# Time mixing of a decoder kernel: differences, low halves of expert weights and x + y formed on TensorE

## The edit

The three differences become pairs of f32 products that add up in one PSUM bank: identity times the greater and minus identity (`less`) times the smaller, in halves of 128 x 512, over a ring of three banks. ScalarE reads them there into the exponentials. The low parts of the expert weights become identity (f32) times the raw weights and minus identity (bf16) times the high part, in six halves, and ScalarE rounds them out of PSUM to bf16. The sum x + y is started in PSUM by identity times x, and the turning back of y, now an ordinary product, adds to it. VectorE takes the moments from PSUM and makes an offset, and ScalarE normalizes out of PSUM. VectorE and GpSimd lose the operations that did this, and the order on TensorE and ScalarE gains the new ones. The lists of semaphore names are left out below.

```diff
@@ -1727,7 +1727,9 @@
         split_sb = lambda name, shape: [sb(f"{name}_{y}", shape, BF16) for y in ("hi", "lo")]
         pairs = lambda name, shape, dt=F32: [sb(f"{name}{i}", shape, dt) for i in range(2)]
         bank = lambda name, n=1: local.enter_context(nc.psum_tensor(f"te_{name}", [P, 512 * n], F32))
-        kv_ps, back_ps, xt_ps, r_ps = bank("kv_ps", 2), bank("back_ps", 2), bank("xt_ps", 2), bank("r_ps")
+        kv_ps, back_ps, xt_ps, r_ps, spare_ps = bank("kv_ps", 2), bank("back_ps", 2), bank("xt_ps", 2), bank("r_ps"), bank("spare_ps")
+        ring = (kv_ps[:, 0:512], kv_ps[:, 512:1024], spare_ps[:])
+        less, less_b = sb("less", [P, P]), sb("less_b", [P, P], BF16)
 
         KINDS = ("gate", "up", "down")
         raw, raw_router = [sb(f"raw_{y}", [P, KT * F]) for y in KINDS], sb("raw_router", [P, KT, EXPERTS])
@@ -1740,6 +1742,13 @@
         def raw_part(kind):
 
             return raw[kind][:].rearrange("p (t n) -> p t n", n=DM if kind == 2 else F)
+
+        z_half = lambda kind: DM if kind == 2 else F
+
+        def z_of(t, kind, c):
+
+            n = t.shape[1] // 2
+            return t[:, c * n:(c + 1) * n, :]
 
         w_rows, w, u, neg_u, neg_w, w_all = sb("w_rows", [KT, 2, P]), sb("w", [P, KT]), sb("u", [P, KT]), sb("neg_u", [P, KT]), sb("neg_w", [P, KT]), sb("w_all", [P, KT, L + 1])
         x4, c = pairs("x4", [P, NT, DM]), sb("c", [P, NT, DM])
@@ -1753,16 +1762,16 @@
         goal_i, token, no_token = pairs("goal_i", [P, 2, NT], I32), sb("token", [P, TILES], I32), sb("no_token", [P, TABLE], I32)
 
         bn, mv = sb("bn", [P, NT, 6]), sb("mv", [P, 4, NT])
...
         stored, x_loaded, sent, raw_in = [stored0, stored1], [x_loaded0, x_loaded1], [sent0, sent1], [gate_in, up_in, down_in]
@@ -1772,7 +1781,9 @@
         before, after = (lambda t: t[:, :, 0:L]), (lambda t: t[:, :, 1:L + 1])
         line = lambda t: t[:].rearrange("p t c -> p (t c)")
         tiles = lambda t, b: t[:, NT * b:NT * (b + 1)]
-        CONST_STEPS, ROUTE_STEPS, GOAL_STEPS = 7, 15, 5
+        CONST_STEPS, ROUTE_STEPS, GOAL_STEPS = 9, 15, 5
+        chunk = lambda t, c: t[:, 2 * c:2 * c + 2, :]
+        half = lambda ps: ps.rearrange("p (t c) -> p t c", c=L)
 
         @block.sync
         def _(sp):
@@ -1781,13 +1792,13 @@
                     sp.wait_ge(v_turned, b)
                 sp.dma_start(c[:], rows(ctx_rows, b)).then_inc(c_loaded, 16)
                 if b > 1:
-                    sp.wait_ge(x_done, b - 1)
+                    sp.wait_ge(x_read, b - 1)
                 sp.dma_start(x4[b % 2][:], rows(x_in, b)).then_inc(x_loaded[b % 2], 16)
 
             def load_weights(e):
                 for kind, name in enumerate(KINDS):
                     if e:
-                        sp.wait_ge(split_lo, 3 * (e - 1) + kind + 1)
+                        sp.wait_ge(low_done, 6 * (e - 1) + 2 * kind + 2)
                     sp.dma_start(raw_part(kind), a[f"L1_ffn_{name}_proj"][e].rearrange("(t p) n -> p t n", p=P)).then_inc(raw_in[kind], 16)
 
             def store(b):
@@ -1826,7 +1837,9 @@
             def turn_keys(b):
                 pe.wait_ge(x_loaded[b % 2], 16 * (b // 2 + 1))
                 if b:
-                    pe.wait_ge(v_done, b)
+                    pe.wait_ge(diff_read, 6 * b)
+                if b > 1:
+                    pe.wait_ge(split_lo, 6 * (b - 1))
                 turn(kv_ps, x4[b % 2], k_turned)
 
             def turn_values(b):
@@ -1834,13 +1847,54 @@
                 pe.wait_ge(k_done, b + 1)
                 turn(kv_ps, c, v_turned)
 
+            def differences(b):
+
+                pe.wait_ge(pp_done, b + 1)
+                if b == 0:
+                    pe.wait_ge(const_step, CONST_STEPS)
+                    pe.wait_ge(v_done, 1)
+                else:
+                    pe.wait_ge(v_done, b + 1)
+                n = 0
+                for more, less_one in ((after(pp), before(pp)), (after(key), after(pp)), (after(key), before(pp))):
+                    for c in range(2):
+                        if n > 2:
+                            pe.wait_ge(diff_read, 6 * b + n - 2)
+                        pe.matmul(half(ring[n % 3]), k.ident[:], chunk(more, c), start=True, stop=False, skip_group_check=True)
+                        pe.matmul(half(ring[n % 3]), less[:], chunk(less_one, c), start=False, stop=True,
+                                  skip_group_check=True).then_inc(diff_done, 1)
+                        n += 1
+
+            def low_parts(e):
+
+                n = 0
+                for kind in range(3):
+                    pe.wait_ge(split_hi, 3 * e + kind + 1)
+                    for c in range(2):
+                        if n < 3:
+                            pe.wait_ge(diff_read, 6 * min(e + 2, B))
+                        else:
+                            pe.wait_ge(split_lo, 6 * e + n - 2)
+                        out = ring[n % 3].rearrange("p (t n) -> p t n", n=z_half(kind))
+                        pe.matmul(out, k.ident[:], z_of(raw_part(kind), kind, c), start=True, stop=False, skip_group_check=True)
+                        pe.matmul(out, less_b[:], z_of(part(kind, e, 0), kind, c), start=False, stop=True,
+                                  skip_group_check=True).then_inc(low_done, 1)
+                        n += 1
+
+            def add_x(b):
+                pe.wait_ge(x_loaded[b % 2], 16 * (b // 2 + 1))
+                if b:
+                    pe.wait_ge(ln_done, NT * b)
+                for i in range(NT):
+                    last = pe.matmul(back_ps[:, i * DM:(i + 1) * DM], k.ident[:], x4[b % 2][:, i, :], start=True, stop=False, skip_group_check=True)
+                last.then_inc(x_read, 1)
+
             def turn_back(b):
                 pe.wait_ge(y_done, b + 1)
-                if b:
-                    pe.wait_ge(x_done, b)
                 for i in range(NT):
                     for t in range(KT):
-                        last = pe.transpose(back_ps[:, i * DM + t * P:i * DM + (t + 1) * P], num[:, t, i * P:(i + 1) * P], k.ident[:])
+                        last = pe.matmul(back_ps[:, i * DM + t * P:i * DM + (t + 1) * P], num[:, t, i * P:(i + 1) * P], k.ident[:],
+                                         start=False, stop=True, skip_group_check=True)
                 last.then_inc(y_turned, 1)
 
             def score_experts(b):
@@ -1869,13 +1923,18 @@
                 last.then_inc(counted, 1)
             turn_keys(0)
             turn_values(0)
+            differences(0)
             for b in range(B):
                 if b + 1 < B:
                     turn_keys(b + 1)
                     turn_values(b + 1)
                 if b:
                     score_experts(b - 1)
+                add_x(b)
+                if b + 1 < B:
+                    differences(b + 1)
                 turn_back(b)
+                low_parts(b)
                 if b:
                     count(b - 1)
             score_experts(B - 1)
@@ -1889,8 +1948,7 @@
             def keys(b):
                 act.wait_ge(k_turned, b + 1)
                 if b:
-                    act.wait_ge(now_log, b)
-                    act.wait_ge(add_log, b)
+                    act.wait_ge(diff_done, 6 * b)
                 act.copy(after(key), by_tile(kv_ps)).then_inc(k_done, 1)
 
             def values(b):
@@ -1901,23 +1959,41 @@
 
             def exps(b):
                 act.wait_ge(w_steps, 4)
-                act.wait_ge(keep_log, b + 1)
-                for t in range(KT):
-                    last = act.activation(keep[:, t, 1:L + 1], keep[:, t, 1:L + 1], ACT.Exp, scale=-1.0, bias=w[:, t:t + 1])
-                last.then_inc(kept, 1)
-                act.wait_ge(add_log, b + 1)
-                act.activation(after(add), after(add), ACT.Exp).then_inc(added, 1)
-                act.wait_ge(now_log, b + 1)
-                for t in range(KT):
-                    last = act.activation(past[:, t, :], now[:, t, :], ACT.Relu, bias=u[:, t:t + 1])
-                last.then_inc(past_steps, 1)
-                for t in range(KT):
-                    last = act.activation(now[:, t, :], now[:, t, :], ACT.Relu, scale=-1.0, bias=neg_u[:, t:t + 1])
-                last.then_inc(now_steps, 1)
-                act.wait_ge(past_steps, b + 1)
+                if b:
+                    act.wait_ge(sum_steps, 4 * b)
+                    act.wait_ge(den_done, b)
+                    act.wait_ge(now_v_done, b)
+                n = 0
+                for c in range(2):
+                    act.wait_ge(diff_done, 6 * b + n + 1)
+                    for t in range(2):
+                        last = act.activation(keep[:, 2 * c + t, 1:L + 1], half(ring[n % 3])[:, t], ACT.Exp, scale=-1.0, bias=w[:, 2 * c + t:2 * c + t + 1])
+                    last.then_inc(diff_read, 1)
+                    n += 1
+                for c in range(2):
+                    act.wait_ge(diff_done, 6 * b + n + 1)
```

(77 more changed lines are left out.)

## What the kernel has to compute

```python
def _wkv(time_decay, time_first, k, v):          # k = x, v = context, (8, 256, 512)
    w = -jnp.exp(time_decay)
    u = time_first
    aa, bb, pp = zeros, zeros, full(-1e+38)
    def step(carry, kv_t):
        aa, bb, pp = carry
        kt, vt = kv_t
        ww = u + kt
        q = jnp.maximum(pp, ww)
        e1 = jnp.exp(pp - q)
        e2 = jnp.exp(ww - q)
        y_t = (e1 * aa + e2 * vt) / (e1 * bb + e2)
        ww2 = pp + w
        q2 = jnp.maximum(ww2, kt)
        e1b = jnp.exp(ww2 - q2)
        e2b = jnp.exp(kt - q2)
        return (e1b * aa + e2b * vt, e1b * bb + e2b, q2), y_t
    ...
x = _layernorm(x + _L1_xattn_ref(8, 256, 512, time_decay, time_first, x, ctx_2048))
x = _layernorm(x + _L1_ffn_ref(x, router_w, gate_proj, up_proj, down_proj))   # 8 experts, 2 per row
```

## Where the time went without the edit

| | |
|---|---|
| time, median of 3 runs | 2716.6 us (2714.3 to 7428.91) |
| the profiled execution's own time | 2720.56 us |
| its span in the trace | 2718.8 us |
| busy over the span | PE 2038.4, DVE 1811.0, ACT 1181.1, POOL 929.9 us |
| the stretch 2229 to 2268 us, in the time mixing | DVE 36.62, POOL 23.94, ACT 17.22, PE 8.66 of 39 us busy; granted TensorE clock 0.50 |

### One profiled run, no edit

How to read it: one execution, slowest core, us unless ns; L and a number is a source line. 1 busy time by engine, 2 the same in 40 slices (tenths; PEclk the granted TensorE clock), 3 DMA queues, 4 the chain that set the end, 5 groups by cost and what they waited for, 6 DMA issues and landing times. The chain is left out here.

```text
span 2718.8 us, 53177 instructions
## 1 busy us (share of the span) xinstructions
PE 2038.4 (75%) x17898; PEld 1455.6 (54%) x17898; DVE 1811.0 (67%) x3678; ACT 1181.1 (43%) x2804; POOL 929.9 (34%) x816
## 2 busy tenths in 40 slices
PE   4699999999999999995763589989984212209970
PEld 4578777878787878783321255556542112105530
DVE  5556757575757575754787847777875999954434
ACT  2444443444444444342334246666662544413432
POOL 0034444444444444443211201112112466542226
PEclk7799999999999999997885689899986555559985
DMA  4500000000000000003222210010002153223335
GB/s 182 182 1 1 24 0 23 0 23 0 23 0 23 0 23 0 17 0 127 103 90 84 102 38 9 24 40 31 16 16 79 62 77 68 72 66 105 117 112 189
DMA packets 76370, 146.51 MB, mean 54 GB/s; under 512 B 7512, under 2 KB 17025, under 8 KB 75489
## 3 DMA queue, kind: packets, MB, share of 16 engines
q1 hardware_dynamic: 69520, 126.46, 14.2%
q0 software_dynamic: 6736, 18.66, 2.3%
HBM read 109.60 MB, written 35.49 MB: 53 GB/s over the span
## 5 line engine op out<-in xcount | busy, mean ns | idle before, releaser
L733 POOL TENSOR_TENSOR ys_lo<-y,ys_hi 128x256 bf16<-128x256 f32 x128 | 86.1, 673 | 596.4 <-ACT ys_hi L599 596.4
L131 PE MATMUL bc_ps<-xt_hi,win_hi 128*128 128x256 bf16 x1024 | 279.8, 273 | 0.0
L131 PE MATMUL bc_ps<-xt_lo,win_hi 128*128 128x256 bf16 x1024 | 279.7, 273 | 0.0
L131 PE MATMUL bc_ps<-xt_hi,win_lo 128*128 128x256 bf16 x1024 | 279.6, 273 | 0.0
L728 POOL TENSOR_TENSOR mixs_lo<-mix,mixs_hi 128x768 bf16<-128x768 f32 x128 | 212.3, 1658 | 137.6 <-ACT mixs_hi L594 137.6
L591 ACT ACTIVATE decay<-decay 128x768 f32<-128x768 f32 x128 | 108.3, 846 | 287.2 <-DVE decay L633 287.2
L620 DVE TENSOR_TENSOR xv_lo<-xz_ps,xv_hi 128x256 bf16<-128x256 f32 x128 | 54.2, 423 | 210.7 <-ACT th L589 210.7
L131 PE MATMUL xz_ps<-win_hi,xt_hi 128*128 (+1 forms) x1024 | 178.1, 219 | 0.0
L131 PE MATMUL xz_ps<-win_lo,xt_hi 128*128 (+1 forms) x1024 | 178.1, 219 | 0.0
L131 PE MATMUL xz_ps<-win_hi,xt_lo 128*128 (+1 forms) x1024 | 178.1, 219 | 0.0
L633 DVE SCALAR_TENSOR_TENSOR decay<-e_ps,run_col,far 128x256 f32<-128x256 f32 (+1 forms) x512 | 177.5, 409 | 0.3
(11 more groups left out here) (478 smaller groups left out, 6664.3 us busy)
## 6 DMA issues: line engine op xcount, KB each, us to landing
in_rows<-in_L_attn_W_in_dram SPq DMA_DIRECT2D x16, 1024.0 KB, 5.3
expert_rows<-mo_y SPq DMA_DIRECT2D x39, 256.0 KB, 2.0
out_rows<-in_L_attn_W_out_dram SPq DMA_DIRECT2D x4, 1024.0 KB, 11.8
x_sb<-in_x_dram SPq DMA_DIRECT2D x8, 512.0 KB, 4.3
res<-in_x_dram SPq DMA_DIRECT2D x8, 512.0 KB, 3.8
x_scratch<-res SPq DMA_DIRECT2D x8, 512.0 KB, 2.8
cx_x<-x_scratch SPq DMA_DIRECT2D x8, 512.0 KB, 5.6
cx_c<-in_ctx_dram SPq DMA_DIRECT2D x8, 512.0 KB, 6.5
```

What stands on the lines that cost most here:

```text
L131: last = pe.matmul(out, lhs[i], rhs[j], start=start and n == 0, stop=stop and n == len(PARTS) - 1, skip_group_check=not check)
L733: pool.tensor_tensor(ys[1][:], y[:], ys[0][:], ALU.subtract).then_inc(y_lo, 1)
```

## On the chip

Slower: a run takes 1.8% more time than it did.

The changed kernel took 2767.09 us (median of 4 runs, 2763.89 to 2770.81) against 2718.88 us for the kernel before: a ratio of 1.0184, 95% interval 1.0158 to 1.0209. Of the 4 runs of the kernel before one took 7428.91 us, for a reason that no trace shows; the ratio leaves it out, and the median of the other three is 2716.60 us. The change made the kernel slower by about 50 us. The profiled execution has a span of 2767.8 us, 49.0 us more than before.

What follows compares the result with a forecast made beforehand. The prediction took a chain of waits between TensorE, VectorE and ScalarE as the bound: about 40 us at full clock plus 3 for the clock, so +24 us over seven steps and some 8 for the opening: 2750 us, range 2685 to 2840.

Steps and rivals of the forecast that it cites:

- VectorE stops being the pace at about 27 us of its own work a step: Late stage of seven steps: VectorE's work falls from 36.6 busy us to roughly 27 us, no longer setting the pace.
- A product costs 0.85 us at full clock and 1.7 us at half: TensorE: estimated time of one new f32 product of 512 columns, 0.85 us at full clock, 1.7 us at half.
- The clock rises, but each burst starts low: TensorE clock, 0.50 before: rises for most of the differences but starts each burst low, costing 3 us a step.
- x and differences 12 us, closing and low parts 7 us: Chain terms at full clock: TensorE's x and differences 12 us; ScalarE's late exponentials, high parts, closing and low parts 7 us.
- A step of 43 to 44 us: Each of seven steps: chain of about 40 us plus 3 us for the clock, against 40.3 us before; +24 us altogether.
- The sum of the whole: Whole kernel: +24 us for seven steps and some 8 us for the first differences, giving 2750 us.
- 8 us more for the first differences: Opening of the stage: first differences at half clock with nothing beside them, some 8 us more.
- The other side: waits hide behind one another and a step takes 35 us, 2680 us: Strongest faster case: the chain's waits overlap and the clock stays up, 35 us a step, 2680 us; no separate chance given.

## Looking back

### Why the prediction was nearly right, and 17 us short

The kernel was predicted at 2750 us, slower by 1.2%; it took 2767 us, slower by 1.8% (2716.6 us before, ratio 1.0184, interval 1.0158 to 1.0209).

The main cause of the measured slowdown is the differences: made by twelve f32 products on TensorE and read from PSUM by ScalarE's exponentials, they put VectorE into a chain of waits with these two engines that is longer than VectorE's own work. VectorE's work in the stage fell by about a third (busy 25.3 us in a step of 46 us, where it was 36.6 of 39 us), but it then stood idle for ScalarE's odds, 74.8 us in six steps, and for TensorE's count, 33.3 us in five. With the differences alone given back to VectorE and GpSimd the kernel took 2706.75 us, 60 us less. That the harm came through waits and not through the amount of TensorE work is shown by order alone, with every product kept: with the count moved in front of the low parts it took 2732.27 us, 35 us less, with the exponential of the odds moved in front of the last exponentials 2750.26 us, 17 us less, and with both 2714.86 us, 52 us less. The wait for the count comes from the low parts in front of it and was there without the differences too (43.4 us in seven steps), but a step then took 38.2 us: a loss against the kernel before came only with the differences. In the trace the twelve products also stand in front of the turning back of the present y, from 2256.9 to 2267.2 us; what that place costs was not tested.

Point by point:

- *VectorE stops being the pace at about 27 us of its own work a step.* Right: 25.3 us busy in 46 us. Some 3.7 us of that gain is not removed work but contention that ended: the running-maximum scan took 3496 ns on average before and 2294 ns after, the addition into num 2666 and 1218 ns, the first product with the guess 2241 and 1217 ns, though none of them was touched. With the low parts given back to GpSimd the scan took 3495 ns again. The Trainium skill ("SBUF — State Buffer", section "SBUF: two separate sides") says that the port pair that VectorE and GpSimd share is an exclusive lock, held for a whole instruction. The runs agree that the two engines hold each other up: the scan's length changed with GpSimd's split alone, by 1.2 us.
- *A product costs 0.85 us at full clock and 1.7 us at half.* Right. The trace records each f32 product as two halves. In the step shown, one product followed the next after 0.86 us (2256.93, 2257.79, 2258.64, 2259.51 us) at a granted clock of 1.00; the opening products on x ran at 0.50, with 0.85 us for each half.
- *The clock rises, but each burst starts low.* Right. It was granted at 0.50 from 2254 to 2256 us, after the light stretch of the sums, and at 1.00 from 2257 to 2267 us; between 2280 and 2283 us, after 4.3 idle microseconds, it was 0.59. Two products on x at half clock and about two low products cost some 3.4 us a step more than at full clock; 3 us were put down.
- *x and differences 12 us, closing and low parts 7 us.* Nearly right: from the first product on x at 2253.65 us to the last difference at 2267.2 us it was 13.6 us; from the offset at 2277.9 us to the last product in front of the count at 2285 us it was 7 us. Both hold the loss to the low clock, so 20.6 us stand against the 22 us put down, 12 and 7 and 3 for the clock. The count behind the low parts was in the sum, and its place there was worth 35 us.
- *A step of 43 to 44 us.* This step of the prediction was mis-sized: it measured 46.3 us. That is 6.9 us more than the 39.4 us before, where 3.4 us were forecast on 40.3 us, the length of one single step. The sum let the moments start as soon as y was turned back. VectorE's program has the last part of the routing before them, and that needs the exponential of the odds, which ScalarE takes only behind all exponentials of the next sequence. In the trace y was turned back at 2269.2 us and the moments began at 2273.9 us, 4.7 us that no term of the sum held. With that exponential alone moved forward the step took 43.7 us and the kernel 2750.26 us, so the wait for it was worth 2.6 us a step and 17 us in all.
- *The sum of the whole.* That the forecast missed by just these 17 us is in part luck. The seven steps grew by 48 us where 24 us were forecast, the opening by 2 us less than forecast, and the rest of the kernel, put down as unchanged, took 5 us less.
- *8 us more for the first differences.* The opening of the stage grew by 6.1 us. There 8 us stood for the differences at half clock with nothing beside them; the clock rose during the second of the twelve products, sooner than assumed.
- *The other side: waits hide behind one another and a step takes 35 us, 2680 us.* It didn't come. Even with both orders mended a step took 39.0 us (first sum scan from 2106.1 to 2378.9 us).

Of the three parts, x + y with the normalizing was a gain: alone it took 2703.73 us (ratio 0.9949, 0.9932 to 0.9965), where 2702 us was expected. Adding the low parts to it changed nothing that can be measured (2706.75 us). Adding the differences to both cost 60 us. What stays open is whether turning y back in front of the differences would make them a gain, and what the count in front of the low parts gives without the differences, where VectorE still waited 43.4 us for it in seven steps; neither was tried.

### What to carry to other kernels

When work moves from a full engine to an idle one, don't compare busy times: write down, for the receiving engine, what stands behind the new work in its program order, and who waits for that. Small instructions (here a two-column exponential and five 8-column products) that close a loop between engines should stand in front of long batches that are ready at the same time; their place here was worth 52 us, the sum of two waits of the chain. And split a change of several parts before judging it: one of three was a gain of 15 us, hidden under one that cost 60 us.

### What the runs showed of the hardware that was not expected

- A VectorE operation on two columns took 2.33 us at 2271.16 us (the same operation takes 0.17 us elsewhere), while GpSimd's product of 128x1024 ran from 2271.11 to 2273.47 us. So a short instruction too is held for nearly the whole of GpSimd's, which fits the lock named above. That it was this lock is argued from the two times.
- Taking the moments from PSUM cost VectorE no more than from SBUF: 699 ns against 694 ns for 512 columns.
- ScalarE's exponential of 256 columns took 471 ns from PSUM and 498 ns from SBUF on average.
